# Half of the second attention's values made early in full fp32, with the context half and the value chunk loaded ahead of both key chunks

## The chip, the cores and the metric

One Trainium2 chip. The same program runs on all 8 cores, each with its own batch element and its own copy of all weights. The time is that of the slowest core in device microseconds; several executions are taken and their median is given.

## What is computed

One decoder layer per core on `x` (256 rows of 1024) with a context of the same shape, in float32:

```
x = x + causal_attention(layernorm(x))              # 32 query heads, 8 key/value heads of 32, rotary positions
x = x + cross_attention(layernorm(x), ctx)          # K = ctx@Wk + bk,  V = ctx@Wv + bv,  Q = h@Wq + bq
x = x + fp8_linear(layernorm(x))                    # block scales of 128
```

The change touches `V = ctx@Wv + bv` of the cross attention ("attention 1" in the code; the causal one is attention 0). Its inner dimension of 1024 is eight blocks of 128, k = 0 to 7.

## The kernel before, in words

**Products.** A float32 product is made from three fast ones. Each operand is split into a rounded high part and a low rest; TensorE (PE) adds high by high, low by high and high by low in `product` (lines 846, 847, 848). The high part of a weight chunk is a copy on ScalarE (ACT, `split_hi`, line 503), the low one a subtraction on GpSimd (POOL, `split_lo`, line 363). The softmax-weighted sums of the heads (`column_groups`, line 1022) are plain float32 matmuls instead, four side by side in column groups of 32.

**Weight chunks.** The weights come in chunks of 128 x 1024 float32 (512 KB), named by matrix, attention and number: K0.0, K0.1, Q0.0, V0.0, Q0.1, V0.1, Q0.2 ... O0.7, K1.0, K1.1, V1.0, Q1.0, Q1.1, V1.1, Q1.2 ... F.7. A chunk of values holds four blocks k, so V1.0 is the first half of the sum for V and V1.1 the second. Chunks go through a ring of 11 places (`w_raw0` to `w_raw10`), loaded by SyncE's (SP) DMA queue in that order as places come free; the first 11 loads wait for nothing. The context `ctx` lies in two halves of 512 KB, each with four blocks k.

**Order.** Every engine has its order written out by hand; it never overtakes. ACT, before attention 0's timeline, splits six chunks (K0.0 to V0.1), and only behind them rounds the two finished key tiles (`tile_high`, line 525). VectorE (DVE) turns each key tile by its rotary angles (`tile_rotate`, lines 669 to 672), and subtracts ACT's high part (`tile_low`, line 680), after which the tile's PSUM bank is free. K0.0 and Q0.0 share bank 4: PE's first product of Q0.0 waits for the bank that `tile_low` of K0.0 frees. `timeline(attn)` then runs a table of slots, one product of a query chunk in each.

**Start.** PE runs 84 small warm-up matmuls on the identity, transposes the normalised x (line 875), transposes the bias rows (line 1073), runs 16 warm-up matmuls more (line 868) and begins K0.0. ACT copies the transposed x (line 516) and DVE subtracts it (line 661).

**Between the attentions.** While DVE makes the second row tile's layer norm (`xn`, line 654), PE computes K1.0, K1.1 and V1.0 from the context, with the transposes of that tile (`transpose_in("h", 1)`) put two products into V1.0. Then it waits for all four transposed pieces h0 to h3 to be drained, and begins Q1.0. The key tiles are spread over the heads by `copied_keys` (line 936), K1.0 right after Q1.0's first product; this takes PSUM banks 0 to 3, of which h2, h3, K1.0 and K1.1 held one each. V1.1's eight products lie inside attention 1's timeline.

Of the kernel before, what the change touches and what calls it, by code (L numbers as in the profile page):

```python
# [42 lines left out]
               + [f"K1.{i}" for i in range(K_CHUNKS)] + ["V1.0", "Q1.0", "Q1.1", "V1.1"]  # L43
               + [f"Q1.{i}" for i in range(2, UNITS)] + [f"O1.{i}" for i in range(O_CHUNKS)]
               + [f"F.{i}" for i in range(O_CHUNKS)])
CHUNK = {name: c for c, name in enumerate(CHUNK_NAMES)}
CHUNKS = len(CHUNK_NAMES)
# [5 lines left out]
assert sorted(LOAD_ORDER) == sorted(HI_ORDER) == sorted(CHUNK_NAMES)  # L53
# [5 lines left out]
for _name in CHUNK_NAMES:  # L59
# [11 lines left out]
HI_AT = [dict(zip(HI_SLOTS[0], HI_ORDER[HI_FIRST:CHUNK["V1.0"]])),  # L71
# [11 lines left out]
            + [("rows", 4), ("K0.0", 4), ("K0.1", 5), ("V0.0", 6), ("V0.1", 7)]  # L83
# [45 lines left out]
CONST_DMAS = 3  # L129
# [5 lines left out]
H0_AT, H1_AT = 5, 2  # L135
SECOND_HALF_AT = [0, 2]

WARM_UP = {"before x": 84, "x": 16, "before y": 0, "y": 16}
# [19 lines left out]
def decoder_layer(nc, x, ctx, chunks, bq2, bk2, bv2, bo2, wf_scale, cos_t, sin_t, out):  # L158
    stack = ExitStack()
    with stack:  # L160
# [47 lines left out]
        bv_sb = sb("bv_sb", [P, KV], FP32)  # L208
        bias_rows = sb("bias_rows", [BIAS_ROWS, P], FP32)
# [52 lines left out]
        ctx_in = sem("ctx_in")  # L262
# [105 lines left out]
        def _(sp):  # L368
# [26 lines left out]

            for tt in range(TT):
# [17 lines left out]
        def _(pool):  # L414
# [24 lines left out]
            def split_context():  # L439
                pool.wait_ge(ctx_in, 32)  # L440
# [58 lines left out]
        def _(act):  # L499
# [77 lines left out]
            for c in range(K_CHUNKS, HI_FIRST):  # L577
# [31 lines left out]
        def _(dve):  # L609
# [79 lines left out]
            def values(attn, tt):  # L689
# [6 lines left out]
                else:  # L696
                    dve.wait_ge(const_in, CONST_DMAS * 16)
                    copied = nc.vector.tensor_tensor(v_sb[:, tt, :], bank(use)[:, 0:KV], bv_sb[:, :], ALU.add)
# [120 lines left out]
            for i in range(K_CHUNKS):  # L819
                tile_low(f"K1.{i}")  # L820
            for half in range(2):
                transposed_low("h", 1, half, ht)
            timeline(1)
# [15 lines left out]
        def _(pe):  # L839
# [321 lines left out]
```

## Time and profile before

| | |
|---|---|
| median of 3 runs | 252.08 us (251.09 to 252.23) |
| the profiled execution's own time | 251.03 us |
| its span, first to last instruction of the slowest core (core 5) | 249.2 us |
| PE busy | 233.9 us (94%) |
| POOL busy | 150.8 us (61%) |
| DVE busy | 144.0 us (58%) |
| ACT busy | 113.5 us (46%) |

Rows give microseconds from the span's start. A matmul's row shows its whole passage through the array, so the distance from one start to the next is the price of one in a row of many, not its own length. In a row of the timeline the first number is the start, the second the time covered, `xN` how many were merged, and in brackets stands the idle time ahead with what ended it. `PEld` is a weight load, `PEclk` the clock granted to TensorE.

### The profile page before, as it was taken

To read this page: it belongs to the slowest core of one execution; us is meant where nothing else is said; L and a number is where in the kernel's file an instruction comes from. 1 tells how busy PE (TensorE), PEld (TensorE's weight loads), DVE (VectorE), ACT (ScalarE), POOL (GpSimd) and SP (SyncE) were. 2 spreads that over 40 slices of the span, in tenths; PEclk is the share of its full clock that TensorE was granted. 3 is DMA by queue.
4 is the path that set the end of the run, shared out by engine and by line. 5 is a ranking of instruction groups with operands and counts; after the bars stand their busy time and mean duration, and the time that the engine had idled before them with its cause. 6 is when DMAs were issued, how large, how long until landed. Compare 5 with 4: busy or idle time off the path is not lost.

```text
span 249.2 us, 6130 instructions; the slowest of 8 cores (248.5 to 249.2 us)
## 1 busy us (share of the span) xinstructions
PE 233.9 (94%) x2597; PEld 195.4 (78%) x2597; DVE 144.0 (58%) x291; ACT 113.5 (46%) x180; POOL 150.8 (61%) x82
## 2 busy tenths in 40 slices
PE   1979999999999989999999999999999999989994
PEld 1969988888889767678999887778876767868783
DVE  3635655568676772373734466675675237999332
ACT  2284532544766544505259536777665752010000
POOL 5099673157699733005269999888997995050500
PEclk9999999999999999999999999999999999999999
DMA  6999809851122200019960459122216020000022
GB/s 143 294 330 337 292 4 249 266 187 46 45 87 84 87 4 3 0 40 272 330 203 3 137 193 281 70 84 88 84 20 239 7 80 0 3 0 0 0 87 84
DMA packets 9119, 29.66 MB, mean 119 GB/s; under 512 B 1146, under 2 KB 1540, under 8 KB 9092
## 3 DMA queue, kind: packets, MB, share of 16 engines
q1 hardware_dynamic: 8496, 28.22, 36.4%
q10 hardware_dynamic: 596, 1.05, 1.1%
q8 instruction: 21, 0.34, 0.5%
q14 instruction: 6, 0.05, 0.1%
HBM read 28.22 MB, written 1.05 MB: 117 GB/s over the span
## 4 chain that ended last, share of the span: by engine, by line
PE 78%; DVE 11%; DMA 4%; issue 2%; ACT 2%; POOL 1%; SPq 1%; DVEq 0%
PE acc L846 14%; PE acc L847 12%; PE acc L848 12%; PE acc L1022 11%; PE heads L962 6%; PE heads L1007 6%; DMA w_raw<-in_chunks 4%; PE heads L848 3%; PE heads L846 3%; PE heads L847 3%; DVE mx L773 3%; PE heads L936 1%; PE heads L997 1%; PE acc L976 1%; PE heads L967 1%
## 5 line engine op out<-in xcount | busy, mean ns | idle before, releaser
L363 POOL TENSOR_TENSOR w_lo<-w_raw,w_hi 128x1024 fp32r<-128x1024 f32 x43 | 102.1, 2397 | 61.9 <-ACT w_hi L503 55.0
L503 ACT ACTIVATE w_hi<-w_raw 128x1024 fp32r<-128x1024 f32 x43 | 44.5, 1058 | 5.9 <-POOL w_raw L453 2.7
L846 PE MATMUL acc<-ht_hi,w_hi 128*128 128x256 f32 x144 | 43.3, 301 | 1.6 <-DVE ht_lo L661 1.6
L773 DVE TENSOR_REDUCE mx<-heads 128x4 fp32r<-128x1024 f32 (+1 forms) x32 | 33.5, 1088 | 15.7 <-PE heads L962 9.2
L847 PE MATMUL acc<-ht_hi,w_lo 128*128 128x256 f32 x144 | 40.6, 282 | 0.0
L848 PE MATMUL acc<-ht_lo,w_hi 128*128 128x256 f32 x144 | 40.6, 282 | 0.0
L846 PEld LDWEIGHTS acc<-ht_hi,w_hi 128*128 128x128 f32 x144 | 27.4, 190 | 6.1 <-issue 5.0
L847 PEld LDWEIGHTS acc<-ht_hi,w_lo 128*128 128x128 f32 x144 | 27.5, 191 | 0.2
L848 PEld LDWEIGHTS acc<-ht_lo,w_hi 128*128 128x128 f32 x144 | 27.5, 191 | 0.0
L543 ACT ACTIVATE probs_a<-heads 128x1024 f32<-128x1024 f32 (+1 forms) x16 | 13.8, 915 | 17.9 <-PE heads L1013 13.0
L543 ACT ACTIVATE probs_b<-heads 128x1024 f32<-128x1024 f32 (+1 forms) x16 | 13.8, 916 | 11.1 <-PE heads L1013 7.6
L846 PE MATMUL acc<-w_hi,on_hi 128*128 128x512 f32 x41 | 17.3, 422 | 0.3 <-DVE on_lo L792 0.3
L962 PE MATMUL heads<-keys,part 32*128 32x256 f32 (+1 forms) x384 | 15.5, 290 | 1.1 <-issue 0.8
L847 PE MATMUL acc<-w_hi,on_lo 128*128 128x512 f32 x41 | 16.1, 392 | 0.0
L848 PE MATMUL acc<-w_lo,on_hi 128*128 128x512 f32 x41 | 16.0, 391 | 0.0
L1007 PE MATMUL heads<-part,keys 32*128 32x256 f32 (+1 forms) x384 | 15.6, 283 | 0.0
L962 PEld LDWEIGHTS heads<-keys,part 32*128 32x128 f32 x384 | 12.6, 184 | 3.6 <-issue 2.9
L792 DVE TENSOR_TENSOR on_lo<-acc,on_hi 128x256 fp32r<-128x256 f32 x16 | 6.7, 422 | 14.8 <-ACT on_hi L560 14.8
L868 PE MATMUL acc<-identb 128*128 128x128 bf16 x132 | 10.2, 250 | 5.4 <-POOL ones_r L434 5.4
L1007 PEld LDWEIGHTS heads<-part,keys 32*128 32x128 f32 x384 | 13.7, 185 | 1.1
L868 PEld LDWEIGHTS acc<-identb 128*128 128x128 bf16 x132 | 9.7, 115 | 5.4 <-POOL ones_r L434 5.4
L846 PE MATMUL heads<-w_hi,on_hi 128*128 128x512 f32 x35 | 13.7, 393 | 0.0
(213 smaller groups left out, 487.0 us busy)
## 6 DMA issues: line engine op xcount, KB each, us to landing
w_raw<-in_chunks SPq DMA_DIRECT2D x43, 512.0 KB, 6.1
xres<-in_x SPq DMA_DIRECT2D x4, 256.0 KB, 4.7
c_raw_lo<-in_ctx SPq DMA_DIRECT2D x2, 512.0 KB, 8.9
out_x<-xres ACTq DMA_DIRECT2D x4, 256.0 KB, 2.4
bo_sb<-in_bo SPq DMA_DIRECT2D x1, 512.0 KB, 7.7
c_raw_hi<-in_chunks SPq DMA_DIRECT2D x1, 512.0 KB, 7.7
c_raw_lo<-in_chunks SPq DMA_DIRECT2D x1, 512.0 KB, 8.5
h_raw_hi<-in_chunks SPq DMA_DIRECT2D x1, 512.0 KB, 6.6
```

Of the source, the lines that this page charges most:

```text
L363: tensor_tensor(lo, raw_place(c), hi.bitcast(FP32), ALU.subtract).then_inc(lo_split[PLACE[c]], 1)
L503: return nc.scalar.activation(dst, src, ACT.Copy)
L543: nc.scalar.activation(probs[n % 2][:, kt, :, q0:S], by_block_of_heads[:, :, kt, q0:S], ACT.Exp, scale=SCALE).then_inc(exp_done, 1)
L773: nc.vector.reduce_max(mx[n % 2][:, qt, :].rearrange("p (g d) -> p g d", d=HD)[:, :, 0], by_block_of_heads[:, :, qt, 0:nk], AX.X).then_inc ...
L792: nc.vector.tensor_tensor(on[1][:, u, :], obank[n % 2], on[0][:, u, :].bitcast(FP32), ALU.subtract).then_inc(on_lo, 1)
L846: high = nc.tensor.matmul(dst, left[0], right[0], start=first, stop=False)
L847: nc.tensor.matmul(dst, left[1], right[0], start=False, stop=False)
L848: return high, nc.tensor.matmul(dst, left[0], right[1], start=False, stop=last)
L868: nc.tensor.matmul(acc[WARM_BANK][:, 0:P], identb[:, :], identb[:, :], start=True, stop=True)
L962: last = nc.tensor.matmul(by_block_of_heads[:, g, qt, 0:nk], q[rows, a, qt * P:(qt + 1) * P], keys[rows, u, b, 0:nk], start=i == 0 and not ...
L1007: last = nc.tensor.matmul(by_block_of_heads[:, g, kt, q0:S], left, right, start=causal and i == 0 and kt == 0, stop=(i == 3 and kt == 1) i ...
L1022: last = nc.tensor.matmul(dst[HD * g:HD * (g + 1), q0:S], left(kt), probs[n % 2][:, kt, g, q0:S], start=kt == 0, stop=kt == 1, tile_positi ...
```

## The change

V1.0's half of the values is taken out of the middle and made at the start, from the raw float32 context half and raw chunk: eight plain float32 matmuls (128 x 128 by 256) in place of the 24 of `product`. DVE adds the bias to them and keeps them in `v1_half`; the second half, still made by `product` in the timeline, is added to that. The chunk V1.0 leaves the ring, is loaded apart and is never split. The sixteen warm-up matmuls ahead of K0.0 are gone. ACT copies the transposed x ahead of the splits of K0.0 and K0.1. SP loads the first context half and V1.0 ahead of K0.0, and the value bias behind the rotary tables. The h1 transposes move from V1.0 to six products into K1.1, and Q1.0 waits for the transposed pieces half by half.

```diff
-WARM_UP = {"before x": 84, "x": 16, "before y": 0, "y": 16}
+WARM_UP = {"before x": 84, "x": 0, "before y": 0, "y": 16}
-H0_AT, H1_AT = 5, 2
+H0_AT, H1_AT = 5, 6
...
                     sp.dma_start(xres[:, tt, cols], x[tt, :, cols]).then_inc(x_in[2 * tt + half], 16)
+            load_context(0)
+            sp.dma_start(v1_raw[:, :], chunks[CHUNK["V1.0"]]).then_inc(v1_in, 16)
             load_up_to(CHUNK["K0.1"])
             for dst, src in ((cos_sb, cos_t), (sin_sb, sin_t)):
                 sp.dma_start(dst[:, :], src).then_inc(rope_in, 16)
+            sp.dma_start(bv_sb[:, :], bv2.unsqueeze(0).to_broadcast([P, KV]), allow_slow_non_contiguous=True).then_inc(bv_in, 16)
...
             rsqrt_guess(0)
-            for c in range(K_CHUNKS):
-                split_hi(act, scalar_copy, c)
             for tt in range(TT):
                 for half in range(2):
                     transposed_high("x", tt, half, ht)
+            split_hi(act, scalar_copy, CHUNK["K0.0"])
...
-            for c in range(K_CHUNKS, HI_FIRST):
+            for c in range(CHUNK["K0.1"], HI_FIRST):
                 split_hi(act, scalar_copy, c)
...
+            dve.wait_ge(bv_in, 16)
+            for tt in range(TT):
+                use = f"early{tt}"
+                wait_full(dve, use)
+                nc.vector.tensor_tensor(v1_half[:, tt, :], bank(use)[:, 0:KV], bv_sb[:, :], ALU.add).then_inc(v1_begun, 1)
...
+            def early_values():
+                pe.wait_ge(ctx_in[0], 16)
+                pe.wait_ge(v1_in, 16)
+                for tt in range(TT):
+                    use = f"early{tt}"
+                    dst = take_bank(use)
+                    for k in range(KT // 2):
+                        last = nc.tensor.matmul(dst[:, 0:KV], kt_view(c_raw[1][:, 0, :], T)[:, k, tt * P:(tt + 1) * P],
+                                                kt_view(v1_raw[:, :], KV)[:, k, :], start=k == 0, stop=k == KT // 2 - 1)
...
             for i in range(K_CHUNKS):
                 for k in range(KT):
+                    if i == K_CHUNKS - 1 and k == H1_AT:
+                        transpose_in("h", 1)
                     project(f"K1.{i}", k, ct)
-            for n in range(KT):
-                if n == H1_AT:
-                    transpose_in("h", 1)
-                project_values(1, n, ct)
-            for i in range(2 * TT):
-                wait_drained(pe, f"h{i}")
```

SP's queue at the start of the program. `w_raw0` and `w_raw1` hold K0.0 and K0.1, `w_raw2` to `w_raw5` Q0.0, V0.0, Q0.1 and V0.1. Before:

```order
L399 DMA xres<-in_x 128x512 x4
L393 DMA w_raw0_55<-in_chunks 128x1024
L393 DMA w_raw1_56<-in_chunks 128x1024
L402 DMA cos_sb<-in_cos 128x256
L402 DMA sin_sb<-in_sin 128x256
L393 DMA w_raw2_57<-in_chunks 128x1024
L393 DMA w_raw3_58<-in_chunks 128x1024
L393 DMA w_raw4_59<-in_chunks 128x1024
L393 DMA w_raw5_60<-in_chunks 128x1024
```

The same place now, with `c_raw_lo` the context's first half and `v1_raw` the chunk V1.0:

```order
L408 DMA xres<-in_x 128x512 x4
L403 DMA c_raw_lo_52<-in_ctx 128x1024
L410 DMA v1_raw_53<-in_chunks 128x1024
L399 DMA w_raw0_56<-in_chunks 128x1024
L399 DMA w_raw1_57<-in_chunks 128x1024
L413 DMA cos_sb<-in_cos 128x256
L413 DMA sin_sb<-in_sin 128x256
L414 DMA bv_sb<-in_bv 128x256
L399 DMA w_raw2_58<-in_chunks 128x1024
L399 DMA w_raw3_59<-in_chunks 128x1024
L399 DMA w_raw4_60<-in_chunks 128x1024
L399 DMA w_raw5_61<-in_chunks 128x1024
```

Two loads of 512 KB stand ahead of every weight chunk, and one more of 128 KB ahead of Q0.0 and all behind it.

ACT's order from the first split or copy to the key tiles (`part0` is the tile of K0.0). Before:

```order
L503 ACTIVATE w_hi0<-w_raw0_55 128x1024
L503 ACTIVATE w_hi1<-w_raw1_56 128x1024
L516 ACTIVATE ht_hi<-heads 128x4x128 x4
L574 ACTIVATE bias_sb<-acc4 128x10
L503 ACTIVATE w_hi2<-w_raw2_57 128x1024
L503 ACTIVATE w_hi3<-w_raw3_58 128x1024
L503 ACTIVATE w_hi4<-w_raw4_59 128x1024
L503 ACTIVATE w_hi5<-w_raw5_60 128x1024
L525 ACTIVATE part0<-acc4 128x256
```

The same place now:

```order
L528 ACTIVATE ht_hi<-heads 128x4x128 x4
L515 ACTIVATE w_hi0<-w_raw0_56 128x1024
L585 ACTIVATE bias_sb<-acc4 128x10
L515 ACTIVATE w_hi1<-w_raw1_57 128x1024
L515 ACTIVATE w_hi2<-w_raw2_58 128x1024
L515 ACTIVATE w_hi3<-w_raw3_59 128x1024
L515 ACTIVATE w_hi4<-w_raw4_60 128x1024
L515 ACTIVATE w_hi5<-w_raw5_61 128x1024
L537 ACTIVATE part0<-acc4 128x256
```

The four copies of x stand ahead of the first split; the key tile still stands behind the split of V0.1 (`w_raw5`).

PE's order between the attentions, around the transposes of h1. After them, before:

```order
L875 MATMUL heads<-ident,xn_54 128x128 x8
L846 MATMUL acc6<-w_hi0,ct_hi 128x256
L847 MATMUL acc6<-w_hi0,ct_lo 128x256
L848 MATMUL acc6<-w_lo0,ct_hi 128x256
...
L846 MATMUL acc4<-ht_hi,w_hi1 128x256
L847 MATMUL acc4<-ht_hi,w_lo1 128x256
L848 MATMUL acc4<-ht_lo,w_hi1 128x256
L936 MATMUL heads<-part2,pick 128x512 x4
```

After them now, whole:

```order
L892 MATMUL heads<-ident,xn_55 128x128 x8
L863 MATMUL heads<-ct_hi,w_hi10 128x256
L864 MATMUL heads<-ct_hi,w_lo10 128x256
L865 MATMUL heads<-ct_lo,w_hi10 128x256
L863 MATMUL heads<-ct_hi,w_hi10 128x256
L864 MATMUL heads<-ct_hi,w_lo10 128x256
L865 MATMUL heads<-ct_lo,w_hi10 128x256
L863 MATMUL acc4<-ht_hi,w_hi0 128x256
L864 MATMUL acc4<-ht_hi,w_lo0 128x256
L865 MATMUL acc4<-ht_lo,w_hi0 128x256
L936 MATMUL heads<-part2,pick 128x512 x4
```

Before, six products stood between the transposes and Q1.0 (`acc4`); now two of K1.1 stand there.

## Rows read from the trace of the kernel before

**Rows 1.** Span and mean granted clock of two cores.
```profile
core 2: 248.8 us, clock 0.998
core 5: 249.2 us, clock 0.999
```

**Rows 2.** The page: granted TensorE clock over 40 slices.
```profile
PEclk9999999999999999999999999999999999999999
```

**Rows 3.** Timeline of core 5, PE, at the start of the program.
```profile
14.24 1.07 PE L868 MATMUL acc<-identb 128*128 128x128 bf16 x16
16.90 0.36 PE L846 MATMUL acc<-ht_hi,w_hi 128*128 128x256 f32 x1 [1.59 <-DVE ht_lo L661]
22.92 0.36 PE L846 MATMUL acc<-ht_hi,w_hi 128*128 128x256 f32 x1
```

**Rows 4.** Timeline of core 5, ACT, at the start.
```profile
12.48 1.06 ACT L503 ACTIVATE w_hi<-w_raw 128x1024 fp32r<-128x1024 f32 x1 [1.22 <-DMA w_raw<-in_chunks]
15.68 2.01 ACT L503 ACTIVATE w_hi<-w_raw 128x1024 fp32r<-128x1024 f32 x2
19.75 1.06 ACT L503 ACTIVATE w_hi<-w_raw 128x1024 fp32r<-128x1024 f32 x1 [0.20 <-DMA w_raw<-in_chunks]
21.87 0.39 ACT L525 ACTIVATE part<-acc 128x256 fp32r<-128x256 f32 x1 [1.06 <-DVE acc L672]
```

**Rows 5.** Timeline of core 4, ACT: the four copies of x.
```profile
12.86 2.07 ACT L516 ACTIVATE ht_hi<-heads 128x512 fp32r<-128x512 f32 x4 [0.60 <-PE heads L875]
```

**Rows 6.** Timeline of core 5, POOL: the first seven splits.
```profile
12.19 16.49 POOL L363 TENSOR_TENSOR w_lo<-w_raw,w_hi 128x1024 fp32r<-128x1024 f32 x7 [6.87 <-DVE xn L654]
```

**Rows 7.** Core 5, the eighth chunk's load: its issue, and from issue to landing.
```profile
L393 SPq DMA_DIRECT2D w_raw<-in_chunks x1: 577/577/577, 9.1 to 9.1; - x1
...
DMA to landing us min/median/max: 13.4/13.4/13.4
```

**Rows 8.** The same load on core 2.
```profile
L393 SPq DMA_DIRECT2D w_raw<-in_chunks x1: 687/687/687, 9.0 to 9.0; - x1
...
DMA to landing us min/median/max: 14.8/14.8/14.8
```

**Rows 9.** Stretches of core 5; behind PEclk the DMA share and GB/s.
```profile
12.00:20.00 8.00, 6.41 (x67) 6.08 (x65) 2.53 (x5) 6.39 (x10) 7.81 (x4) 1.00 0.99 333
```

**Rows 10.** Timeline of core 2, ACT and PE: last early split, K0.0's tile, Q0.0.
```profile
20.55 1.06 ACT L503 ACTIVATE w_hi<-w_raw 128x1024 fp32r<-128x1024 f32 x1 [0.19 <-DMA w_raw<-in_chunks]
21.51 0.36 ACT L525 ACTIVATE part<-acc 128x256 fp32r<-128x256 f32 x1
22.54 0.36 PE L846 MATMUL acc<-ht_hi,w_hi 128*128 128x256 f32 x1 [0.42 <-DVEq L687]
```

**Rows 11.** Timeline of core 5, PE, float32 matmuls of the heads' sums.
```profile
158.16 1.07 PE L1022 MATMUL acc<-probs_b,v_sb 128*32 128x256 f32 x16
159.05 1.05 PE L1022 MATMUL acc<-probs_b,ones 128*32 128x256 f32 x16
```

**Rows 12.** The page: weight loads of `product` (mean ns behind the bar).
```profile
L846 PEld LDWEIGHTS acc<-ht_hi,w_hi 128*128 128x128 f32 x144 | 27.4, 190 | 6.1 <-issue 5.0
```

**Rows 13.** Timeline of core 5, PE, K1.0, transposes, Q1.0's first and second product.
```profile
119.79 0.28 PE L846 MATMUL heads<-ct_hi,w_hi 128*128 128x256 f32 x1
126.27 1.04 PE L875 MATMUL heads<-ident,xn 128*128 128x128 f32 x8
129.29 0.28 PE L846 MATMUL acc<-ht_hi,w_hi 128*128 128x256 f32 x1
130.58 0.28 PE L846 MATMUL acc<-ht_hi,w_hi 128*128 128x256 f32 x1
```

**Rows 14.** Timeline of core 5, DVE, between the attentions.
```profile
123.54 0.82 DVE L654 TENSOR_SCALAR xn<-xres,mv,rstd 128x1024 f32<-128x1024 f32 x1
126.30 0.48 DVE L684 SCALAR_TENSOR_TENSOR part<-heads,bias_sb,part 128x256 fp32r<-128x256 f32 x1 [1.55 <-ACT part L529]
127.53 1.29 DVE L661 TENSOR_TENSOR ht_lo<-heads,ht_hi 128x512 fp32r<-128x512 f32 x2 [0.74 <-ACT ht_hi L516]
```

More of the change, by code:

```diff
@@ L42 @@
                + [f"Q0.{i}" for i in range(2, UNITS)] + [f"O0.{i}" for i in range(O_CHUNKS)]
-               + [f"K1.{i}" for i in range(K_CHUNKS)] + ["V1.0", "Q1.0", "Q1.1", "V1.1"]
+               + [f"K1.{i}" for i in range(K_CHUNKS)] + ["Q1.0", "Q1.1", "V1.1"]
                + [f"Q1.{i}" for i in range(2, UNITS)] + [f"O1.{i}" for i in range(O_CHUNKS)]
                + [f"F.{i}" for i in range(O_CHUNKS)])
+CHUNKS = len(CHUNK_NAMES)
+CHUNK_NAMES.append("V1.0")
 CHUNK = {name: c for c, name in enumerate(CHUNK_NAMES)}
-CHUNKS = len(CHUNK_NAMES)
 LOAD_ORDER = (CHUNK_NAMES[:CHUNK["O1.6"]] + ["F.0", "F.1", "O1.6", "O1.7", "F.4", "F.5", "F.6", "F.2", "F.3", "F.7"])
@@ L58 @@
 PLACE, _ring = [], 0
-for _name in CHUNK_NAMES:
+for _name in CHUNK_NAMES[:CHUNKS]:
     if _name[0] == "F" and int(_name[2:]) in F_PLACE:
@@ L82 @@
 USE_BANK = ([(f"x{i}", i) for i in range(2 * TT)]
-            + [("rows", 4), ("K0.0", 4), ("K0.1", 5), ("V0.0", 6), ("V0.1", 7)]
+            + [("rows", 4), ("early0", 6), ("early1", 7), ("K0.0", 4), ("K0.1", 5), ("V0.0", 6), ("V0.1", 7)]
             + [(f"K0.{i} {g}", g) for i in range(K_CHUNKS) for g in range(G)]
@@ L128 @@
 VALUES_AT = 25
-CONST_DMAS = 3
+CONST_DMAS = 2
 CONSTS = 12
@@ L261, in decoder_layer @@
         x_in = [sem(f"x_in{i}") for i in range(2 * TT)]
-        ctx_in = sem("ctx_in")
+        ctx_in = [sem(f"ctx_in{i}") for i in range(2)]
+        v1_in = sem("v1_in")
+        bv_in = sem("bv_in")
+        v1_begun = sem("v1_begun")
         raw_in = {p: sem(f"raw_in_{p}") for p in PLACES}
@@ L394, in load_up_to, with load_context @@
                     loaded[0] += 1
+            def load_context(i):
+                sp.dma_start(c_raw[1][:, i, :], ctx[:, i, :]).then_inc(ctx_in[i], 16)
             for tt in range(TT):
@@ L439, in split_context @@
             def split_context():
-                pool.wait_ge(ctx_in, 32)
+                for i in range(2):
+                    pool.wait_ge(ctx_in[i], 16)
+                    wait_full(pool, f"early{i}")
                 raw = c_raw[1][:, :, :].rearrange("p h d -> p (h d)")
@@ L696, in values @@
                 else:
-                    dve.wait_ge(const_in, CONST_DMAS * 16)
-                    copied = nc.vector.tensor_tensor(v_sb[:, tt, :], bank(use)[:, 0:KV], bv_sb[:, :], ALU.add)
+                    dve.wait_ge(v1_begun, TT)
+                    copied = nc.vector.tensor_tensor(v_sb[:, tt, :], bank(use)[:, 0:KV], v1_half[:, tt, :], ALU.add)
                 copied.then_inc(acc_out[BANK[use]], 1)
@@ L818, in _ @@
             normalise(NORM["h"] + 1)
-            for i in range(K_CHUNKS):
-                tile_low(f"K1.{i}")
+            tile_low("K1.0")
             for half in range(2):
                 transposed_low("h", 1, half, ht)
+            tile_low("K1.1")
             timeline(1)
@@ L885, in project @@
                 w = weights(name, P) if k == 0 else [kt_view(h, P) for h in place(CHUNK[name])]
+                if name == "Q1.0" and k % (KT // 2) == 0:
+                    for tt in range(TT):
+                        wait_drained(pe, f"h{2 * tt + k // (KT // 2)}")
                 dst = take_bank(name) if k == 0 else bank(name)
@@ L901, in project_values @@
                 w = weights(name, KV) if n % KT == 0 else [kt_view(h, KV) for h in place(CHUNK[name])]
-                dst = take_bank(use) if k == 0 else bank(use)
+                first = 0 if attn == 0 else KT // 2
+                dst = take_bank(use) if k == first else bank(use)
                 high, last = product(dst[:, 0:KV], [h[:, k, tt * P:(tt + 1) * P] for h in of_t],
-                                     [h[:, kk, :] for h in w], k == 0, k == KT - 1)
+                                     [h[:, kk, :] for h in w], k == first, k == KT - 1)
                 if n % KT == 0:
@@ L907, in project_values @@
                 if k == KT - 1:
+                    last.then_inc(acc_full[BANK[use]], 1)
+            def early_values():
+                pe.wait_ge(ctx_in[0], 16)
+                pe.wait_ge(v1_in, 16)
+                for tt in range(TT):
+                    use = f"early{tt}"
[3 more added lines that the diff above has]
+                                                kt_view(v1_raw[:, :], KV)[:, k, :], start=k == 0, stop=k == KT // 2 - 1)
                     last.then_inc(acc_full[BANK[use]], 1)
```

24 lines of the change are left out of this document (13 added, 11 removed).

## The prediction, made before the changed kernel ran

> **What bounds the kernel now.** The view of the cores comes first: spans of 248.8 and 249.2 us at a clock of 0.998 and more [rows 1], so no core is throttled and the page's clock row reads 9 everywhere [rows 2]. PE is busy for 94% of the span, and its timeline shows products that start every 0.36 us without a gap: from 119.79 to 126.27 lie 18 of them, 6.48 us [rows 13]. So the kernel is one long PE queue, and its length is set by (a) what PE issues and (b) the few places where it waits. The timeline of the start shows two such places. K0.0 begins at 16.90, 1.59 us after PE had nothing to do, when DVE has subtracted the last transposed x. Q0.0 begins at 22.92, that is 6.02 us later [rows 3]. It waits for K0.0's bank, which comes free behind ACT's copy of the key tile: 21.87 to 22.92, 1.05 us [rows 4]. On core 2 that is the whole cause: ACT splits V0.1 at 20.55, as soon as it has landed, turns to the tile at 21.51, and PE starts Q0.0 at 22.54, 1.03 us behind it, after an idle 0.42 us [rows 10]. From Q0.0's start to the end of the span both cores need the same: 249.2 - 22.92 = 226.3 and 248.8 - 22.54 = 226.3 [rows 1, 3, 10]. So what the change does ahead of Q0.0 can be read off Q0.0's start, and all after it is PE's queue.
>
> **Removed from the middle.** The 24 matmuls of V1.0 are eight products of 0.36 us, 2.9 us, in a stretch where PE never idles [rows 13]. They also covered the drain of the h1 transposes, so I follow that. Let T be the start of those transposes, 126.27 before. The lows of the two h1 pieces begin at T + 1.26 and end at T + 1.9 and T + 2.55 [rows 14]. Q1.0 begins at T + 3.02 (129.29) behind six products and never sees them [rows 13]. Now T comes after 14 products of K1, at 119.79 + 14 x 0.36 = 124.83; `xn` is finished at 123.54 + 0.82 = 124.36 [rows 13, 14], so T itself waits for nothing, with 0.5 us to spare. Two products follow, and PE is ready for Q1.0 at T + 3.02 - 1.44 = T + 1.6. It must wait for the first piece, T + 1.9 and a signal: about T + 2.0, a wait of 0.4. One product of Q1.0 later come four key copies, 0.93 us together (130.58 - 129.65, where 129.65 is 129.29 + 0.36 [rows 13]). The last needs the bank of K1.1, whose low part on DVE is now queued behind the two pieces: T + 2.55 + 0.48 and signals, T + 3.15 [rows 14]. So the copies end at about T + 3.4 = 128.2, against 130.58 before: **2.35 us saved**, 0.5 less than the work removed. Bounds: 2.9 if nothing waits, 2.0 if both waits are twice as long. What ACT and POOL no longer split (1.06 and 2.36 us) I count at nothing: between the attentions no PE wait in this trace ends on them. The second half's addition costs DVE the same instruction with another operand.
>
> **Added at the start, on PE.** The early products begin where the warm-ups did, 14.24 [rows 3]; their two loads take the places of K0.0 and K0.1, and K0.1 had landed at 12.48 [rows 4]. A float32 product of 256 columns: four run side by side in column groups, and two such sets start 0.89 us apart from the next two (158.16 to 159.05), so 0.445 us for each pass [rows 11]. Eight are 3.6 us, to 17.8. That row is for weights of 32 columns. For 128 columns the nearest row is the load of 190 ns [rows 12]: if the two loads of each product (the 16 instructions in rows 11 are eight products) lie bare, 16 x 0.19 = 3.0 us come on top, to 20.8. From below, products as quick as a fast one would end near 15.2. I take 3.6, since loads lie under matmuls everywhere in this trace.
>
> **Added at the start, on ACT and POOL.** With no split ahead of them, the copies of x start at 12.86 as on core 4 and take 2.07, to 14.9 [rows 5]. K0.0's split follows (1.06, to 16.0), POOL's low part (16.49 / 7 = 2.36) ends at 18.35 [rows 6]. K0.0's data are there: it is now the third load, and the third chunk was split at 15.68 without a wait for a DMA, behind 256 KB that now come later [rows 4]. So PE starts K0.0 at about **18.5**, 1.6 us later than before, and the early products up to 17.8 cost nothing. By PE alone Q0.0 would then start at 18.5 + 6.0 = 24.5.
>
> **Moved, in the DMA queue.** This is where I see the larger price. ACT's order still has the split of V0.1 ahead of K0.0's tile. V0.1 was the sixth chunk loaded; it becomes the eighth, plus 128 KB of bias. The eighth landed at 9.1 + 13.4 = 22.5 on core 5, and at 9.0 + 14.8 = 23.8 on core 2 [rows 7, 8]. The bias adds 0.131 MB at 333 GB/s, 0.4 us [rows 9]: 22.9 and 24.2. The other way gives nearly the same: 19.75 + 1.18 MB / 333 GB/s = 19.75 + 3.5 = 23.3 [rows 4, 9]. Behind the landing come 0.96 us to the tile and 1.03 to 1.05 to Q0.0 [rows 4, 10]: Q0.0 at **24.9 on core 5, 26.2 on core 2**. Against PE's own 24.5 the DMA wins on both. Before, on core 5, the tile waited for DVE's rotation instead (1.06 us idle [rows 4]).
>
> The Trainium skill (DMA: Bandwidth & Descriptors, section Bandwidth) puts the limit of a core's HBM side near 358 GB/s and that of the fabric at 435; by these the 1.18 MB would take 3.3 or 2.7 us, and the latter would bring V0.1 of core 5 to 22.5 and so Q0.0 to 24.5. The measured 333 GB/s decides here.
>
> **Sum.** Span = Q0.0's start + 226.3 - 2.35. Core 5: 24.9 + 223.95 = 248.85. Core 2: 26.2 + 223.95 = 250.15. The slowest of eight counts, and which core gets its loads last changes, so I choose near the late one: 249.9, that is +0.7 on 249.2. The profiled execution took 251.03 for its span of 249.2; its changed counterpart would take 251.7. The median of the runs stands 1.05 above the profiled one, so 252.08 + 0.7 = **252.8 us**: a hair slower, within 0.5% (1.26 us), which is about what a measurement of this kernel can tell from no change.
>
> **Rivals.**
> 1. *The loads aren't what ends the wait.* If they land 0.4 us (core 5) to 1.7 us (core 2) earlier than I set, Q0.0 starts at 24.5 everywhere: 24.5 + 223.95 = 248.45, -0.75, 251.3 us. For it: the margin on core 5 is 0.4 only. Against: on core 2 the mechanism is already seen before the change.
> 2. *Slower: bare weight loads in the early products.* K0.0 then starts at about 20.9, Q0.0 at 26.9, span 250.85: +1.65, 253.7 us. It decides from the point where the early products last over 5.9 us (K0.0 past 20.2, so that Q0.0 passes 26.2). Against: in no stream of this trace does a load lie bare.
> 3. *Slower loads.* With 1.2 MB more in the queue all eight cores are drawing at once; if V0.1 lands at 25 on one core, Q0.0 starts at 27, +1.75, 253.8. Rows 8 against rows 7 show 1.3 us of scatter, so 0.8 more is possible.
> 4. *More is saved than I see.* No wait at h1 (2.9 instead of 2.35) together with rival 1's start gives 247.9: -1.3, 250.8. For it: the two waits are fractions of a microsecond that hang on two signals. Against: it needs both misses on one side.
> 5. *The clock falls,* as 16 warm-ups are gone and PE idles ahead of K0.0 and of Q0.0. The trace shows an idle 1.59 us ahead of K0.0 [rows 3] with the granted clock still at 1.00, the 2.4 GHz level [rows 2, 9]; the new gaps of about 0.7 and 0.4 to 1.7 us are no longer. At the lower level the 16 products of K0 would take 5.8 us more: +5, 257. The Trainium skill (TensorE: Matmul & The Clock Gate, section Why this matters for your kernels) warns that idle gaps between bursts of matmuls bring the half clock back, which would speak against the dropped warm-ups; by the row it does not happen.
>
> **How the numbers follow.** Forecast 0.50; rival 1 0.17; rival 2 0.12; rival 3 0.10; rival 4 0.08; rival 5 0.03. Faster by over 0.5%: rival 4 and a third of rival 1, 0.13. Slower by over 0.5%: rivals 2 and 5, most of 3, a little of the forecast, 0.25. Within: 0.62. The range of 8 in 10 reaches from a little below rival 1 (251.0) to just past rivals 2 and 3 (254.0); the forecast's own is 251.8 to 253.6.
>
> **What the changed profile would show.** Eight early products from 14.2 to about 17.8, each 0.45; K0.0 at 18.5 with POOL's `w_lo` as releaser; ACT waiting for the DMA ahead of V0.1's split at 22.9 or later, and the tile right behind it without idle time; Q0.0 at 25 to 26 with a PE gap ahead of it; the stretch from K1.0's first product to Q1.0's second 2.35 shorter than the 10.8 of before; a PE wait of about 0.4 on `ht_lo` there. I am wrong in the DMA step if the tile still waits for DVE's rotation, and in the PE step if the early products last past 18.5.

## The result, and the profile after

| | before | after |
|---|---|---|
| median | 251.59 us (250.95 to 252.23, 4 runs) | 256.69 us (256.26 to 257.34, 4 runs) |
| the profiled execution | 251.03 us, span 249.2 | 256.39 us, span 254.6 |

The ratio is 1.0205 with a 95% interval of 1.0164 to 1.0246: slower, by 5.1 us, where 0.7 us were forecast; whether it is slower by more than 2% the interval leaves open. In some executions (all of experiments 1, 2 and 6, nearly all of experiment 5, the larger part of experiment 8, and a few of the other kernels and of the kernel before) pairs of cores stood at a mean granted clock of 0.90 or less and the time was 265 to 280 us; the times and spans below leave those cores out, and no ratio rests on them.

The view of the cores answers to [rows 1]. Before, the two cores shown lay within 0.4 us of each other (all eight within 0.7, 248.5 to 249.2); after, the eight are spread over 6.7 us, and the long spans go with the lower clocks on four of the five late cores:

```profile
core 0: 252.2 us, clock 0.993
core 1: 254.6 us, clock 0.987
core 2: 253.5 us, clock 0.993
core 3: 248.8 us, clock 0.999
core 4: 253.5 us, clock 0.993
core 5: 248.3 us, clock 1.000
core 6: 247.9 us, clock 0.998
core 7: 251.6 us, clock 0.999
```

Three cores are faster than the slowest of before, and all run the same program. So what was lost is not in the instructions, but in what they met. The page's clock row, of slowest core 1, shows where (each digit is 6.4 us; it answers to [rows 2]):

```profile
PEclk9999599999999999999999999999999999999999
```

PE on core 1 at the start, answering to [rows 3]:

```profile
13.80 3.72 PE L939 MATMUL acc<-v_raw,c_raw_lo 128*128 128x256 f32 x16
18.23 0.36 PE L863 MATMUL acc<-ht_hi,w_hi 128*128 128x256 f32 x1 [0.71 <-POOL w_lo L369]
...
28.60 0.55 PE L863 MATMUL acc<-ht_hi,w_hi 128*128 128x256 f32 x1 [4.39 <-DVEq L697]
...
29.38 0.41 PE L863 MATMUL acc<-ht_hi,w_hi 128*128 128x256 f32 x1
...
30.02 0.41 PE L863 MATMUL acc<-ht_hi,w_hi 128*128 128x256 f32 x1
```

(`DVEq` is VectorE's sequencer, which gives the bank of K0.0 free behind `tile_low`.) The early products (16 matmul instructions) and K0.0 lie near where they were forecast. Q0.0 starts at 28.60 instead of 26.2 at the latest, after 4.39 us of idle time, and its products then come every 0.64 us (29.38 to 30.02) in place of 0.36. ACT on the same core, answering to [rows 4, 10]:

```profile
12.44 2.07 ACT L528 ACTIVATE ht_hi<-heads 128x512 fp32r<-128x512 f32 x4 [3.05 <-PE heads L892]
...
20.18 1.06 ACT L515 ACTIVATE w_hi<-w_raw 128x1024 fp32r<-128x1024 f32 x1 [3.48 <-DMA w_raw<-in_chunks]
...
26.61 1.06 ACT L515 ACTIVATE w_hi<-w_raw 128x1024 fp32r<-128x1024 f32 x1 [2.03 <-DMA w_raw<-in_chunks]
27.58 0.37 ACT L537 ACTIVATE part<-acc 128x256 fp32r<-128x256 f32 x1
```

The same on core 6, the fastest:

```profile
17.84 1.06 ACT L515 ACTIVATE w_hi<-w_raw 128x1024 fp32r<-128x1024 f32 x1 [1.59 <-DMA w_raw<-in_chunks]
...
21.65 1.06 ACT L515 ACTIVATE w_hi<-w_raw 128x1024 fp32r<-128x1024 f32 x1 [0.20 <-DMA w_raw<-in_chunks]
22.77 0.39 ACT L537 ACTIVATE part<-acc 128x256 fp32r<-128x256 f32 x1
```

The tile stands right behind the split of V0.1 on both, as forecast, but V0.1 comes 5.0 us later on core 1. The first 2.3 us of it are there with Q0.0's chunk, at 20.18 against 17.84: something ahead of all four chunks was slow. Ahead of them stands the value bias. The rest, 2.6 us, is added between Q0.0's chunk and V0.1. The rate of the transfers by stretches (start and end, length, busy time of five engines, PEclk, DMA share, GB/s), on core 1 and then on core 6, answering to [rows 9]:

```profile
12.00:14.00 2.00, 2.00 (x18) 1.81 (x17) 0.93 (x2) 1.56 (x4) 0.00 (x0) 1.00 0.93 299
14.00:16.00 2.00, 2.00 (x10) 1.77 (x10) 1.56 (x3) 1.87 (x5) 0.37 (x1) 1.00 0.50 146
16.00:18.00 2.00, 1.52 (x8) 0.99 (x6) 0.00 (x0) 0.70 (x1) 2.00 (x2) 1.00 0.91 226
...
24.00:26.00 2.00, 0.22 (x2) 0.01 (x1) 0.00 (x0) 0.58 (x1) 2.00 (x1) 1.00 0.75 168
26.00:28.00 2.00, 0.00 (x0) 0.00 (x0) 0.03 (x1) 1.33 (x2) 2.00 (x2) 0.52 0.98 326
28.00:32.00 4.00, 3.40 (x16) 3.43 (x17) 2.46 (x7) 1.33 (x2) 2.91 (x3) 0.50 1.00 324
```

```profile
14.00:16.00 2.00, 2.00 (x11) 1.77 (x10) 1.14 (x3) 1.87 (x4) 0.82 (x1) 1.00 1.00 331
16.00:18.00 2.00, 1.28 (x7) 0.83 (x7) 0.82 (x2) 0.41 (x2) 2.00 (x2) 1.00 1.02 391
```

On core 1 the rate falls to 146 GB/s at 14 us, to 226 in the next stretch, and once more to 168 at 24 us. That the bias is in flight in the first dip is seen from DVE, which waits for it, on core 1 until 18.88 and on core 6 until 15.97:

```profile
18.88 1.00 DVE L822 TENSOR_TENSOR v_half<-acc,bv_sb 128x256 f32<-128x256 f32 x2 [3.33 <-DMA bv_sb<-in_bv]
```

```profile
15.97 0.43 DVE L822 TENSOR_TENSOR v_half<-acc,bv_sb 128x256 f32<-128x256 f32 x1 [0.86 <-DMA bv_sb<-in_bv]
```

This load is no plain one: `in_bv` is one row of 1 KB, read 128 times, once for each partition. Five of the eight cores show the dip (0, 1, 2, 4 and 7; on core 0 it is deepest, 60 GB/s from 14 to 16 us); two don't (5 and 6), and core 3 a shallow one. In the second dip, at 24 us, the bias has long landed, and experiment 2 shows such a dip without the broadcast.

The same slow load stands in the trace of before, as the first of the late constants, where PE had no need of any transfer. SyncE on core 4 issues it there at 43.67, and it lands 6.0 us later, at 49.7:

```profile
43.67 0.43 SPq L410 DMA_DIRECT2D bv_sb<-in_bv  x1
```

and the stretches of that core show the rate at 31 GB/s for 2 us:

```profile
46.00:48.00 2.00, 2.00 (x26) 1.82 (x25) 0.83 (x3) 2.00 (x4) 0.00 (x0) 1.00 0.99 195
48.00:50.00 2.00, 2.00 (x52) 1.51 (x52) 0.82 (x2) 1.07 (x2) 1.79 (x1) 1.00 0.36 31
50.00:52.00 2.00, 2.00 (x36) 1.61 (x32) 1.37 (x3) 0.80 (x2) 2.00 (x2) 1.00 0.51 202
```

Two broadcasts more stand behind it in the queue: `ws`, one row of 256 B, landed at 51.8, and `bo`, one row of 4 KB read 128 times, at 53.1. From 47 to 51 us this core moved 0.16 MB, which is what the bias and `ws` come to; then the 512 KB of `bo` went at full rate:

```profile
51.00:52.00 1.00, 1.00 (x18) 0.90 (x20) 0.37 (x3) 0.41 (x1) 1.00 (x1) 1.00 0.93 370
```

So not every broadcast is slow; those of the short rows were. It was a row to read before costing the bias at its bytes.

The middle, on core 3, whose clock stayed up, answering to [rows 13]:

```profile
121.54 0.28 PE L863 MATMUL heads<-ct_hi,w_hi 128*128 128x256 f32 x1
...
126.58 1.03 PE L892 MATMUL heads<-ident,xn 128*128 128x128 f32 x8
...
128.79 0.35 PE L863 MATMUL acc<-ht_hi,w_hi 128*128 128x256 f32 x1 [0.47 <-DVE ht_lo L671]
...
130.15 0.28 PE L863 MATMUL acc<-ht_hi,w_hi 128*128 128x256 f32 x1
```

From K1.0's first product to Q1.0's second: 8.61 us, against 130.58 - 119.79 = 10.79 before. That is 2.18 saved, with the forecast wait on `ht_lo` (0.47 for 0.4).

So the slowest core adds up: Q0.0 at 28.60 instead of 22.92 is +5.68, and the rest of the span 254.6 - 28.60 = 226.0 instead of 226.3, -0.3; together +5.4. On the four cores at 0.998 and more the rest takes 224.1 each (248.8 - 24.70 on core 3). So 1.9 of core 1's 226.0 is another thing: its clock.

### The profile page after: what moved, and what is told of

Read it like the earlier page. It is cut to its first block, busy times and chain, and to the rows that moved or that the text cites. A ratio compares the mean times of both kernels' runs of the same rounds, so it can differ in the third digit from the quotient of the medians.

```text
span 254.6 us, 6089 instructions; the slowest of 8 cores (247.9 to 254.6 us)
## 1 busy us (share of the span) xinstructions
PE 235.4 (92%) x2573; PEld 196.1 (77%) x2573; DVE 144.5 (57%) x293; ACT 112.8 (44%) x179; POOL 148.4 (58%) x81
## 4 chain that ended last, share of the span: by engine, by line
PE 73%; DVE 10%; DMA 7%; SPq 3%; issue 2%; ACT 2%; POOL 1%; DVEq 0%
PE acc L863 13%; PE acc L864 10%; PE acc L865 10%; PE acc L1055 10%; DMA w_raw<-in_chunks 7%; PE heads L995 6%; PE heads L1040 6%; PE heads L865 3%; PE heads L864 3%; PE heads L863 3%; DVE mx L783 2%; PE heads L969 1%; PE heads L1030 1%; PE acc L1009 1%; SPq L399 1%
## 5 line engine op out<-in xcount | busy, mean ns | idle before, releaser
L369 POOL TENSOR_TENSOR w_lo<-w_raw,w_hi 128x1024 fp32r<-128x1024 f32 x42 | 99.7, 2396 | 69.7 <-ACT w_hi L515 69.6
L863 PE MATMUL acc<-ht_hi,w_hi 128*128 128x256 f32 x144 | 44.4, 308 | 5.6 <-DVEq L697 4.4
L515 ACT ACTIVATE w_hi<-w_raw 128x1024 fp32r<-128x1024 f32 x42 | 43.7, 1061 | 8.9 <-DMA w_raw<-in_chunks 6.7
L864 PE MATMUL acc<-ht_hi,w_lo 128*128 128x256 f32 x144 | 41.5, 288 | 0.0
L865 PE MATMUL acc<-ht_lo,w_hi 128*128 128x256 f32 x144 | 41.4, 287 | 0.0
L863 PEld LDWEIGHTS acc<-ht_hi,w_hi 128*128 128x128 f32 x144 | 28.3, 196 | 10.5 <-issue 9.3
L864 PEld LDWEIGHTS acc<-ht_hi,w_lo 128*128 128x128 f32 x144 | 28.4, 198 | 0.2
L865 PEld LDWEIGHTS acc<-ht_lo,w_hi 128*128 128x128 f32 x144 | 28.3, 197 | 0.0
L885 PE MATMUL acc<-identb 128*128 128x128 bf16 x116 | 8.7, 247 | 5.4 <-POOL ones_r L444 5.4
L864 PE MATMUL heads<-w_hi,on_lo 128*128 128x512 f32 x35 | 13.6, 390 | 0.0
```

The source lines that it names most:

```text
L369: tensor_tensor(lo, raw_place(c), hi.bitcast(FP32), ALU.subtract).then_inc(lo_split[PLACE[c]], 1)
L515: return nc.scalar.activation(dst, src, ACT.Copy)
L863: high = nc.tensor.matmul(dst, left[0], right[0], start=first, stop=False)
L864: nc.tensor.matmul(dst, left[1], right[0], start=False, stop=False)
L865: return high, nc.tensor.matmul(dst, left[0], right[1], start=False, stop=last)
L885: nc.tensor.matmul(acc[WARM_BANK][:, 0:P], identb[:, :], identb[:, :], start=True, stop=True)
```

## The experiments

Theory: a chain of three. The broadcast of the bias holds up the queue; ACT's order lets V0.1's landing gate K0.0's tile and so Q0.0; and the idle time this leaves on PE brings the clock down. Rivals: the number of small pieces, not their one source, slows the queue; the two large loads ahead do it; the wait alone accounts for the loss, without the clock; the middle saves less than the trace seems to say.

### 1. The bias loaded late

```diff
-            sp.dma_start(bv_sb[:, :], bv2.unsqueeze(0).to_broadcast([P, KV]), ...)   # behind the rotary tables
...
+            (the same line at its old place, as the first of the late constants)
...
-                nc.vector.tensor_tensor(v1_half[:, tt, :], bank(use)[:, 0:KV], bv_sb[:, :], ALU.add)
+                nc.vector.tensor_copy(v1_half[:, tt, :], bank(use)[:, 0:KV])
+                nc.gpsimd.tensor_tensor(v1_half[:, tt, :], v1_half[:, tt, :], bv_sb[:, :], ALU.add)   # later, on POOL
```

> The changed kernel with one part undone: the value bias is loaded at its old place among the late constants (behind O0.5), DVE copies the early products without it, and POOL adds it to them between the attentions; everything that is computed stays. Theory A (the bias load, one 1 KB row read 128 times, is what drags the DMA rate to 40 to 140 GB/s at 14 to 17 us on five cores): the dip is gone on all cores, V0.1 is split by 23.5 at the latest, Q0.0 starts at 24.0 to 25.0 everywhere, no core's clock falls, spans 248 to 249.3, time about 251 us, 5 to 6 us under the changed kernel. Rival B (the dip comes from the two 512 KB loads ahead or from the 1 KB rows of the rotary tables): the dip stays at 14 to 17 us on some cores, Q0.0 still up to 28, time 256 to 257. Both expect no PE wait from POOL's two added instructions.

The dip at 14 to 18 us is gone on every core. Core 1 of this kernel, in the same stretches:

```profile
14.00:16.00 2.00, 2.00 (x13) 1.66 (x12) 2.00 (x4) 2.00 (x4) 0.00 (x0) 1.00 1.04 360
16.00:18.00 2.00, 2.00 (x11) 1.68 (x9) 0.75 (x2) 1.34 (x3) 1.61 (x1) 1.00 0.95 332
```

ACT on that core splits V0.1 at 22.51, and K0.0's tile, as before the change, waits for DVE's rotation instead:

```profile
22.51 1.06 ACT L519 ACTIVATE w_hi<-w_raw 128x1024 fp32r<-128x1024 f32 x1 [0.40 <-DMA w_raw<-in_chunks]
23.98 0.39 ACT L541 ACTIVATE part<-acc 128x256 fp32r<-128x256 f32 x1 [0.41 <-DVE acc L686]
```

On the six cores at full clock V0.1 is split at 20.8 to 23.7, Q0.0 starts at 25.67 at the latest, and the spans are 248.2 to 250.1. So without the broadcast every V0.1 lands at or ahead of the forecast (22.9 to 24.2), with the two 512 KB loads still in front. It was the 128 KB that cost.

### 2. As many small pieces, from 128 different rows

```diff
-            sp.dma_start(bv_sb[:, :], bv2.unsqueeze(0).to_broadcast([P, KV]), ...)
+            sp.dma_start(bv_sb[:, :], cos_t)
```

The bias added is then the cosine table.

> The changed kernel with the bias load replaced, at the same place in the queue, by a load of the same 128 x 1 KB from 128 different rows (the cosine table again), so the values get a wrong bias. Theory A (reading one row 128 times is what is slow): as without the load but for 0.4 us: V0.1 split by 24, Q0.0 at 24 to 25.5, spans 248 to 250, time 251 to 252 us. Rival C (128 small packets more are enough, whatever they read): same as the changed kernel, Q0.0 up to 28, time 256 to 257.

No dip at 14 to 18 us either. On core 3 of this kernel:

```profile
14.00:16.00 2.00, 2.00 (x12) 1.65 (x11) 2.00 (x4) 2.00 (x5) 0.00 (x0) 1.00 1.02 293
16.00:18.00 2.00, 2.00 (x11) 1.57 (x9) 0.64 (x2) 1.26 (x4) 1.71 (x1) 1.00 1.00 343
```

The six cores at full clock span 248.4 to 250.2. V0.1 is split by 24.06 and Q0.0 starts by 26.06, 0.6 us past what was expected. The same bytes in as many packets at the same place are cheap; what is dear is reading one 1 KB row 128 times. The later dip is there without it, on core 0 of this kernel:

```profile
22.00:24.00 2.00, 1.74 (x15) 1.53 (x13) 0.66 (x2) 0.82 (x2) 2.00 (x2) 1.00 0.76 172
```

In the trace of before no core shows it from 20 to 28 us. What makes it stays open; in this kernel V0.1 lands within the forecast in spite of it.

The Trainium skill (DMA: Bandwidth & Descriptors, section Specifications) asks for pieces of 512 B or more for full rate, and 1 KB pieces pass that: the 128 different rows agree with it (293 and 343 GB/s), the one row read again and again does not (146). Why the one row is slow, whether all cores' copies meet in one place of the memory or each core's own reads queue up, no run here tells apart.

### 3. The tile ahead of the splits

```diff
-            for c in range(CHUNK["K0.1"], HI_FIRST):
-                split_hi(act, scalar_copy, c)
-            for i in range(K_CHUNKS):
-                tile_high(f"K0.{i}")
+            for c in range(CHUNK["K0.1"], CHUNK["Q0.1"]):
+                split_hi(act, scalar_copy, c)
+            tile_high("K0.0")
+            split_hi(act, scalar_copy, CHUNK["Q0.1"])
+            tile_high("K0.1")
+            split_hi(act, scalar_copy, CHUNK["V0.1"])
```

> The changed kernel with one order changed on ACT: the copy of the key tile K0.0 stands ahead of the split of Q0.1, and that of K0.1 ahead of the split of V0.1. Theory (the wait for V0.1's landing ahead of the tile is what delays Q0.0, and the idle PE then loses its clock): Q0.0 starts 6.0 us behind K0.0, at 23.8 to 25.3, on every core, however late the loads are; no core's clock falls; spans 248 to 249.5, time 250.5 to 251.5 us. Rival (late loads stop PE somewhere else: Q0.0's own low part or V0.0's): the gap moves to Q0.0 or V0.0 with POOL as the releaser and the time stays above 253.

251.3 us against 251.33 before: 0.9996, interval 0.9971 to 1.0021. The broadcast stays, and so does its dip (110 GB/s from 16 to 18 us on core 3, where ACT waits 3.5 us for the next chunk), yet nothing on PE waits for V0.1:

```profile
20.99 1.06 ACT L515 ACTIVATE w_hi<-w_raw 128x1024 fp32r<-128x1024 f32 x1 [3.50 <-DMA w_raw<-in_chunks]
...
24.01 0.39 ACT L537 ACTIVATE part<-acc 128x256 fp32r<-128x256 f32 x1 [0.44 <-DVE acc L684]
24.29 1.05 ACT L515 ACTIVATE w_hi<-w_raw 128x1024 fp32r<-128x1024 f32 x1
```

The cores span 248.6 to 249.4 at 0.998 and more. The whole 5.4 us come back by an order of two instructions, so ACT's gate is shown as the second link. What remains is no gain: the middle's 2.2 us are spent by K0.0's later start (18.25 to 19.30 over the eight cores, 16.14 to 16.90 before) and the small waits behind it. The same kernel on another chip:

> The kernel with the tiles ahead of the splits and the broadcast bias where the change puts it, once more. Ten of its twelve earlier executions or so ran at full clock: 248.5 to 249.5 us of span and 251.3 again, if the clock belongs to the kernel; 267 if it belongs to the chip or the hour.

0.9988, interval 0.9955 to 1.0022; the profiled spans are 248.2 to 249.3.

### 4. PE kept busy ahead of Q0.0

```diff
+            wait_drained(pe, "early0")
+            warm_up("gap")          # 40 small matmuls between K0.1 and Q0.0
             timeline(0)
```

> The changed kernel with 40 small warm-up matmuls between K0.1 and Q0.0 on PE (3.3 us of PE work in the gap); nothing else is changed. Theory (two separate prices: the late Q0.0, and 1.5 to 2 us more on the cores whose PE idled there and whose clock was granted at half for a while): Q0.0 still starts up to 28.6 on late cores, but every core's clock stays above 0.997 and its span is its Q0.0 start plus 224.1; cores with early loads lose up to 2.5 us to the warm-ups (Q0.0 at about 27). Slowest span 252 to 253, time 254 to 255 us. Rival (the clock falls for another reason than the idle gap, or costs nothing of its own): the clock of some cores is still at 0.987 to 0.993 and the time is 256 to 257.

1.015, interval 1.0109 to 1.019: of the loss of 1.0205 about a quarter goes, although the two intervals overlap and the warm-ups themselves stand ahead of Q0.0 and hold the early cores back (six of the eight spans of the profiled execution are 251.2 to 251.4). They take 2.41 us, where 3.3 were reckoned, and the expectation that no clock falls missed on core 5. Core 3 and core 5 of this kernel show both sides. Core 3 starts Q0.0 later than any core of the changed kernel (its timeline, then its stretch):

```profile
24.80 2.41 PE L885 MATMUL acc<-identb 128*128 128x128 bf16 x40
29.01 0.36 PE L863 MATMUL acc<-ht_hi,w_hi 128*128 128x256 f32 x1 [1.81 <-DVEq L697]
```

```profile
28.00:32.00 4.00, 2.99 (x23) 2.98 (x24) 2.50 (x7) 1.56 (x4) 3.58 (x2) 1.00 1.00 331
```

and still needs 253.2 - 29.01 = 224.2 to the end: no clock lost. Core 5 waited 1.95 us behind its warm-ups, and lost some:

```profile
28.20 0.36 PE L863 MATMUL acc<-ht_hi,w_hi 128*128 128x256 f32 x1 [1.95 <-DVEq L697]
```

```profile
28.00:32.00 4.00, 3.80 (x21) 3.83 (x22) 2.06 (x6) 1.33 (x2) 3.65 (x3) 0.63 0.98 322
```

253.8 - 28.20 = 225.6. So the clock is a price of its own, 1.4 us here and 1.9 on core 1 of the changed kernel, beside the wait. The counts over all executions say the same of its link to the wait. At a mean clock of 0.987 to 0.993 stood 14 of the 32 core readings of the changed kernel, 1 of 24 here, none of 62 in experiments 1 and 2, and 1 of 160 in experiment 3. The kernel before has it too: 16 of 380, one core of 250.4 to 251.6 us in about every third execution.

### 5. Both repairs

The edits of 1 and 3 together, twice on one chip.

> The changed kernel with both repairs: bias loaded late and added by POOL, and ACT's key tiles K0.0 and K0.1 ahead of the splits of Q0.1 and V0.1. Everything is computed. Theory (once the loads run at full rate and the tile waits for none of them, only K0.0's start, 18.0 to 19.3, is left as a price, against 2.2 us saved in the middle): Q0.0 at 24.0 to 25.2, spans 248.1 to 249.2, slowest near 249.0, time 250.5 to 251.2 us, ratio to before 0.997 to 1.000. Rival (bias at its old place or POOL's additions cost something in the middle): 252 us or more, with a PE wait on v1_half's addition.

> The kernel with both repairs once more, beside the other two. If its clock of 0.81 belongs to the kernel, the cores lie at 264 to 266 us again and the time at 267 to 268; if it belonged to the chip or the hour, spans are 248 to 249.5 us and the time 250.3 to 251.2.

Of the first, eight readings of cores at full clock remain, 248.0 to 249.3 us. Of the second 70 remain, 247.8 to 249.9, and two executions had all cores there: 251.17 and 251.14 us, where before took 251.77 (median of 25). Those are nearly the spans of experiment 3 (247.9 to 250.6). Once the tile stands first the broadcast costs nothing, and late loading adds nothing to it: the two links are in series, and cutting one is enough. No version here that computes everything is faster than before by what a measurement of this kernel can tell.

### 6. The two large loads behind the key chunks

```diff
+            load_up_to(CHUNK["K0.1"])
             load_context(0)
             sp.dma_start(v1_raw[:, :], chunks[CHUNK["V1.0"]]).then_inc(v1_in, 16)
-            load_up_to(CHUNK["K0.1"])
```

> The changed kernel with one order changed in SP's queue: K0.0 and K0.1 are loaded first, the context half and the value chunk behind them. The broadcast bias and ACT's order stay. Theory (what hurts is the broadcast ahead of Q0.0 and the eighth place of V0.1, both unchanged here): the same dip of the DMA rate, V0.1 split at up to 26.6, Q0.0 up to 28, clocks of some cores at 0.987 to 0.993, time 255.5 to 257.5 us. Early products start at 14.2 to 15 as their loads land near 14, K0.0 at 18.3 to 19.5 as before. Rival (loading the key chunks third and fourth is what costs): 2 us or more back, time 254 us or less.

Over five executions ten readings of cores at full clock remain: 248.7 to 256.7 us, where the changed kernel's 32 lie at 247.9 to 255.5. The profile has two of them. Core 3 (255.1, clock 0.987) is the changed kernel's case again: V0.1 gates the tile, and PE waits 3.47 us ahead of Q0.0. Core 2 (252.2, 0.993) is not. Its early products waited for their own chunk, which now loads later, and ran at the lower clock:

```profile
16.98 5.38 PE L939 MATMUL acc<-v_raw,c_raw_lo 128*128 128x256 f32 x16 [2.07 <-DMA v_raw<-in_chunks]
```

K0.0 started at 22.01 there (18.87 to 19.53 on the others, 18.3 to 19.5 expected), and Q0.0 at 28.14 without a wait. With both repairs as well:

> Both repairs of the kernel with late bias and early key tiles, and the key chunks loaded ahead of the context half and the value chunk. Everything is computed. Theory (the early products stand ahead of K0.0 in PE's queue, and ACT splits K0.0 behind the copies of x, so K0.0 cannot start before 18.0 wherever its load stands): K0.0 at 18.1 to 19.3, the same as with the loads ahead, time 250.5 to 251.3 us, within 0.3 us of the kernel with both repairs. Rival (the early products then wait for their loads): K0.0 at 19.5 or later and 1 us more.

Eight readings remain, 248.1 to 254.1; three of them (254.1, 251.9, 251.5, at clocks of 0.987 to 0.993) lost time in spite of both repairs. No profile has them. In the profiled execution the early products of all cores but one wait for their chunk, 0.65 to 2.46 us, and K0.0 starts at 18.38 to 19.93, so the wait of core 2 above is the likely cause, but not a shown one. Such few readings are a weak base. Nothing in them speaks for the order of the two large loads as the cause of the loss; loading them behind brings a wait of its own.

### 7. The saving in the middle alone

```diff
-            early_values()
...
+                nc.vector.memset(v1_half[:, tt, :], 0.0)
```

The start is that of before, warm-ups included; the first half of the values is left out and taken as zero.

> The middle of the change alone: the first half of the second attention's values is left out altogether (zeros in its place), so there are no early products and no early loads; the start is as in the kernel before (key chunks first, their splits ahead of the copies of x, 16 warm-ups), the order between the attentions is the changed kernel's. Theory (the removed products are worth 2.2 us, the start was the whole loss): Q0.0 at 22.3 to 22.9 as before, spans 246.3 to 247.0, time 249.2 us, 2.2 below before. Rival (part of the loss lies between the attentions, in the waits for h2 and K1.1): less than 1.5 us below before.

249.66 us, ratio 0.9868 with an interval of 0.9821 to 0.9915, on a chip where before took 252.9. K0.0 starts at 16.72 on core 0, the spans are 246.3 to 248.2, seven of eight below 247.4, against 249.2: about 2 us, the size read in the middle. The ratio says over 3 us, because six of the eleven executions of before taken beside it had a core at 0.992 or 0.993. So the saving is real, and it is the start that takes it back. One core of this kernel, with the start of before and its 16 warm-ups, lost its clock as well: core 5 idled 1.89 us ahead of K0.0, read 0.57 from 18 to 22 us, and spans 248.2.

### 8. One early block in place of four

The edits of 5, with one early product for each row tile and the 16 warm-ups behind it. It leaves three quarters of the first half out.

> As the kernel with the bias loaded late and the tiles ahead of the splits, with all its loads, but only the first of the four early float32 blocks of each row tile is made (three quarters of the first half of V are left out), and the 16 bfloat16 warm-ups of before stand behind it. Question: what brings the granted clock of 0.81, seen from about 20 to about 180 us in that kernel. Theory A (the eight early float32 products, made on all cores at full load rate): the level of 0.81 is gone or rare, spans 248 to 249.5 us, time 250.3 to 251.2. Theory B (the undisturbed loads, or the even start of the cores, without regard to what TensorE does at 14 us): the level stays, spans of 264 to 266 us on most cores.

The granted clock of 0.81 came in 7 of 10 executions, against 10 of 12 of the kernel with all eight products beside it; it is not rare, so theory A fails, and what brings that level stays open. The three executions with every core at full clock took 251.32 to 252.29 us, ratio 0.9979 (0.9935 to 1.0022).

## Why the prediction was wrong

**Early products on PE:** right. They cover 3.72 us (forecast 3.6, to which the passage of the last matmul comes on top), and K0.0 waits for POOL and not for them on every core. Rival 2's bare weight loads did not appear.

**Copies, split and K0.0's start:** right in the main. Copies at 12.44 on core 1 (forecast 12.86), K0.0 at 17.8 to 19.3 over the eight cores (forecast 18.5 for all), released by POOL's `w_lo`.

**The gate:** the mechanism was right: ACT waits for V0.1 and turns to the tile 0.97 us later (26.61 to 27.58), and Q0.0 follows 1.02 us behind that.

**V0.1's landing, the step that failed.** The prediction put it: "The bias adds 0.131 MB at 333 GB/s, 0.4 us". It costs more on five of the eight cores. V0.1 was split at 21.65 (core 6) to 26.61 (core 1), where 22.9 to 24.2 were forecast; on the slowest core the term was 2.4 us too small. Experiment 1 takes the broadcast away and all landings fall back to the forecast or below it; experiment 2 shows that it is the one source row, not the bytes or their number. That fits the 2.3 us which Q0.0's chunk had already lost on core 1; the later dip stands in experiment 2 as well, where V0.1 still landed within the forecast. A mean rate of a stretch of large loads was used for a transfer of another kind, though the trace of before had that very transfer, in a stretch of 31 GB/s.

Rival 3 was this branch in words ("all eight cores are drawing at once"), with 25 as its landing and 253.8 us as its time; it named neither the transfer nor its size. Its reason, the sheer volume, falls with experiment 2, which moves as much by then and shows no dip at 14 us.

**The clock (rival 5).** Dismissed at 0.03, "by the row it does not happen". That row showed 1.59 us of idle time at the start, and the new gaps of 0.4 to 1.7 were sized from the landing that failed. With gaps of 1.77, 2.70, 2.86 and 4.39 us the clock of cores 0, 2, 4 and 1 did fall, to the 1.2 GHz level (0.50), and cost 1.4 to 1.9 us each. The rival named both gaps but priced the one ahead of K0.0, at 5 us; it was the one ahead of Q0.0, and less. That its 257 us lies next to the measured 256.69 is luck, since most of the loss is the wait. The Trainium skill (TensorE: Matmul & The Clock Gate, section Why this matters for your kernels) warns against idle gaps between bursts of matmuls; core 1 (4.39 us) agrees with it. So the second error came in large part out of the first: a gap that grows past what the trace of before shows can't be priced by that trace's clock. One trace was also too few. Other executions of the kernel before, taken later, had one core at 0.992 or 0.993 in about every third, so "it does not happen" was true of the one execution read.

**The middle:** right. 2.18 saved on core 3 for 2.35, the wait on `ht_lo` 0.47 for 0.4; experiment 7 has it alone.

**The sum.** For the late core the prediction had 250.15. Add 2.4 for the landing, 1.9 for the clock and 0.15 for the middle: 254.6, core 1's span. In each of the four executions some core was hit (slowest 254.4 to 255.5), so the median has it whole.

## What to carry to other kernels

Cost a load by its own kind: look up the same transfer where it stands now, and read the rate around it, not its bytes over the mean rate; a short row spread to all partitions belongs where nobody waits behind it in the queue. Where an in-order engine has a small step that frees the bound engine's bank behind a step that waits for a load, put the small one first: here two moved instructions took back 5 us. And where a forecast leaves the bound engine a longer gap than the trace of before shows, put the clock's fall beside it as a price of its own, and look at the clocks of more than one execution before calling such a fall absent.

## What the runs showed of the hardware

- One 1 KB row read 128 times (128 KB in all) pulled a core's load rate from some 300 GB/s to 146 over 2 us on core 1 and to 60 on core 0, and held back the loads behind it; the same count of 1 KB rows from different places ran at 293 to 343 GB/s, and one 4 KB row read 128 times at 370. It does not hit every core: cores 5 and 6 kept 331 GB/s and more.
- The length of the gap alone doesn't order the clock's fall. It fell after 1.77 us on core 0 of the changed kernel; it did not after 1.81 on core 3 of experiment 4, after 1.85 on core 0 of experiment 2, and after 3.36 on core 7 of the changed kernel:

```profile
27.53 0.35 PE L863 MATMUL acc<-ht_hi,w_hi 128*128 128x256 f32 x1 [3.36 <-DVEq L697]
```

```profile
28.00:30.00 2.00, 2.00 (x20) 2.00 (x19) 1.47 (x5) 0.70 (x2) 2.00 (x2) 1.00 0.96 336
```

- On core 1, where PE had idled from 24.21, the clock reads 0.52 from 26 us and 0.50 from 28 to 32, although PE was busy again from 28.60, and only then comes back:

```profile
32.00:34.00 2.00, 2.00 (x11) 1.85 (x11) 0.01 (x1) 0.47 (x1) 2.00 (x1) 0.77 0.95 311
```

- A plain float32 product of 128 x 128 by 256 costs 0.445 us in a row of them, against 0.36 for the three matmuls that `product` issues: the 16 instructions start from 13.80 to 17.14 on core 1 (13.80 + 3.72, less the 0.38 that the last one takes), and two make a product.
